# Epsilon of four LayerNorms as a third triple of the aggregated statistics, in a two-layer post-norm network

## What was changed

`bn_aggr` is given three triples in place of two. The third holds count 0, mean 0 and 128 times epsilon as sum of squared deviations; it is written once, by two memsets among VectorE's first instructions, and `bn_stats` fills the other two as before. The 16 additions of epsilon, their buffer and their semaphores are gone; the power reads the variance from `bn_aggr`'s result. Ahead of the first `bn_aggr` VectorE waits for the memsets' semaphore.

```diff
-        stats = sb("stats", [P, 4, BLK, 6])
+        stats = sb("stats", [P, 4, BLK, 9])
         mv = sb("mv", [P, 4, BLK, 2])
-        var_eps = sb("var_eps", [P, 4, BLK])
...
             def root(stage, i):
-                nc.gpsimd.tensor_tensor(rstd[:, stage, i:i + 1], var_eps[:, stage, i:i + 1], minus_half[:, :],
-                                        ALU.pow)._wait_ge(s_eps[stage], i + 1).then_inc(s_root[stage], 1)
+                nc.gpsimd.tensor_tensor(rstd[:, stage, i:i + 1], mv[:, stage, i, 1:2], minus_half[:, :],
+                                        ALU.pow)._wait_ge(s_aggr[stage], i + 1).then_inc(s_root[stage], 1)
...
             v.memset(us[:, :, 0:1], 1.0 / P ** 0.5).then_inc(s_vset, 1)
+            v.memset(stats[:, :, :, 6:8], 0.0).then_inc(s_vset, 1)
+            v.memset(stats[:, :, :, 8:9], P * EPS_LN).then_inc(s_vset, 1)
             v.memset(max_wide[:, :, :, :].rearrange("p q i c -> p (q i c)").bitcast(F32), 0.0).then_inc(s_vset, 1)
...
             def moments(stage, i):
-                v.bn_stats(stats[:, stage, i, :], BRANCH[stage][i][:, 0:P])._wait_ge(s_y[stage], i + 1).then_inc(s_stats[stage], 1)
+                v.bn_stats(stats[:, stage, i, 0:6], BRANCH[stage][i][:, 0:P])._wait_ge(s_y[stage], i + 1).then_inc(s_stats[stage], 1)

             def aggr(stage, i):
+                if (stage, i) == (0, 0):
+                    dve.wait_ge(s_vset, 5)
                 v.bn_aggr(mv[:, stage, i, :], stats[:, stage, i, :])._wait_ge(s_stats[stage], i + 1).then_inc(s_aggr[stage], 1)
-
-            def eps(stage, i):
-                v.tensor_scalar(var_eps[:, stage, i:i + 1], mv[:, stage, i, 1:2], EPS_LN, None, ALU.add)._wait_ge(s_aggr[stage], i + 1).then_inc(s_eps[stage], 1)
...
-            last_ctx_recip(1); last_ctx_norm(1); copy_power(1); moments(0, 0); moments(0, 1); aggr(0, 0); aggr(0, 1)
-            eps(0, 0); eps(0, 1); copy_power(2); moments(0, 2); norm(0, 0); moments(0, 3); norm(0, 1); copy_t(0, 0)
+            copy_power(2); moments(0, 2); norm(0, 0); moments(0, 3); norm(0, 1); copy_t(0, 0)
...
-            moments(3, 1); aggr(3, 1); eps(3, 1); product(2); norm(3, 1); product(3); moments(3, 2); aggr(3, 2)
-            eps(3, 2); moments(3, 3); aggr(3, 3); eps(3, 3); norm(3, 2); norm(3, 3)
+            moments(3, 1); aggr(3, 1); product(2); norm(3, 1); product(3); moments(3, 2); aggr(3, 2)
+            moments(3, 3); aggr(3, 3); norm(3, 2); norm(3, 3)
```

More of the change, by code:

```diff
@@ L291, in build_program @@
         s_aggr = [sem(f"norm_{k}_moments_ready") for k in range(4)]
-        s_eps = [sem(f"norm_{k}_variances_ready") for k in range(4)]
         s_root = [sem(f"norm_{k}_inverse_deviations_ready") for k in range(4)]
@@ L792, in _ @@
             last_ctx_recip(1); last_ctx_norm(1); copy_power(1); moments(0, 0); moments(0, 1); aggr(0, 0); aggr(0, 1)
-            eps(0, 0); eps(0, 1); copy_power(2); moments(0, 2); norm(0, 0); moments(0, 3); norm(0, 1); copy_t(0, 0)
-            aggr(0, 2); aggr(0, 3); eps(0, 2); copy_t(0, 1); copy_power(3); eps(0, 3); norm(0, 2); copy_b(0)
+            copy_power(2); moments(0, 2); norm(0, 0); moments(0, 3); norm(0, 1); copy_t(0, 0)
+            aggr(0, 2); aggr(0, 3); copy_t(0, 1); copy_power(3); norm(0, 2); copy_b(0)
@@ L795, in _ @@
             copy_b(1); norm(0, 3); copy_t(0, 2); copy_b(2); copy_t(0, 3); copy_b(3); moments(1, 0); aggr(1, 0)
-            eps(1, 0); norm(1, 0); moments(1, 1); aggr(1, 1); eps(1, 1); moments(1, 2); norm(1, 1); aggr(1, 2)
-            eps(1, 2); moments(1, 3); norm(1, 2); aggr(1, 3); eps(1, 3); add(0, 0); norm(1, 3); add(1, 0); add(0, 1)
+            norm(1, 0); moments(1, 1); aggr(1, 1); moments(1, 2); norm(1, 1); aggr(1, 2)
+            moments(1, 3); norm(1, 2); aggr(1, 3); add(0, 0); norm(1, 3); add(1, 0); add(0, 1)
@@ L798, in _ @@
             add(2, 0); add(1, 1); add(0, 2); add(3, 0); add(2, 1); add(0, 3); add(1, 2); add(4, 0); add(3, 1)
             add(1, 3); add(2, 2); add(5, 0); add(4, 1); add(2, 3); add(3, 2); add(6, 0); add(5, 1); add(3, 3)
-            add(4, 2); moments(2, 0); add(6, 1); aggr(2, 0); add(4, 3); add(5, 2); eps(2, 0); add(7, 1); add(5, 3)
-            add(6, 2); norm(2, 0); moments(2, 1); add(6, 3); add(7, 2); aggr(2, 1); eps(2, 1); add(7, 3); add(8, 2)
-            norm(2, 1); add(8, 3); moments(2, 2); aggr(2, 2); eps(2, 2); product(0); norm(2, 2); moments(2, 3)
@@ L803, in _ @@
-            aggr(2, 3); eps(2, 3); product(1); norm(2, 3); moments(3, 0); aggr(3, 0); eps(3, 0); norm(3, 0)
-            moments(3, 1); aggr(3, 1); eps(3, 1); product(2); norm(3, 1); product(3); moments(3, 2); aggr(3, 2)
-            eps(3, 2); moments(3, 3); aggr(3, 3); eps(3, 3); norm(3, 2); norm(3, 3)
+            add(4, 2); moments(2, 0); add(6, 1); aggr(2, 0); add(4, 3); add(5, 2); add(7, 1); add(5, 3)
+            add(6, 2); norm(2, 0); moments(2, 1); add(6, 3); add(7, 2); aggr(2, 1); add(7, 3); add(8, 2)
@@ L807, in _ @@
+            norm(2, 1); add(8, 3); moments(2, 2); aggr(2, 2); product(0); norm(2, 2); moments(2, 3)
+            aggr(2, 3); product(1); norm(2, 3); moments(3, 0); aggr(3, 0); norm(3, 0)
+            moments(3, 1); aggr(3, 1); product(2); norm(3, 1); product(3); moments(3, 2); aggr(3, 2)
+            moments(3, 3); aggr(3, 3); norm(3, 2); norm(3, 3)
         @block.tensor
```

## The program it belongs to

```python
def _layernorm(x, axis=-1, eps=1e-05):
    m = jnp.mean(x, axis=axis, keepdims=True)
    v = jnp.var(x, axis=axis, keepdims=True)
    return (x - m) / jnp.sqrt(v + eps)

x = L0_attn_x                               # (8, 512, 128)
x = _layernorm(x + latent_attention(x))     # 16 heads of 8, causal softmax
x = _layernorm(x + low_rank_gelu_mlp(x))    # 128 -> 32 -> 512 -> 32 -> 128
x = _layernorm(x + linear_recurrence(x))    # h = h A^T + x B^T, y = h C^T; A, B, C spectrally normalized
x = _layernorm(x + int_silu_mlp(x))         # gated, hidden 384, weights integer / 127
```

## Where the time went without the edit

| | |
|---|---|
| time, median of 3 (lowest to highest) | 101.28 us (101.11 to 101.57) |
| profiled execution: time, span of the slowest core | 101.42 us, 99.9 us |
| spans of the 8 cores | 98.2 to 99.9 us |
| granted TensorE clock, mean of each core | 0.983 to 1.000 |
| busy: PE, DVE, ACT, POOL | 91.5, 68.2, 53.3, 45.0 us |
| `bn_aggr`, 16 of 128x6 | 2.7 us, 176 ns each |
| addition of epsilon, 16 of 128x1 | 2.4 us, 152 ns each |
| power on GpSimd, 16 of 128x1 | 8.8 us, 551 ns each |

### One profiled run, no edit

The page is one execution under the profiler, slowest core; times in us unless marked ns, Lnnn a source line. Parts: engine busy times, 40 slices in busy tenths (PEclk is TensorE's granted clock), DMA queues, the critical chain, the costliest instruction groups (busy, mean ns, idle before and its releaser), DMA issues.

```text
span 99.9 us, 2428 instructions; the slowest of 8 cores (98.2 to 99.9 us)
## 1 busy us (share of the span) xinstructions
PE 91.5 (92%) x807; PEld 61.2 (61%) x807; DVE 68.2 (68%) x213; ACT 53.3 (53%) x126; POOL 45.0 (45%) x106
## 2 busy tenths in 40 slices
PE   4899989999999999999999777999999999999950
PEld 1352253755767545344354346878879999999940
DVE  3855969997857989998224003896456799876861
ACT  3116655473457858978978496117866710323300
POOL 6400995010895869998987400350233002223230
PEclk9999999999999999999999999999999999999999
DMA  1450375333000000000300000000000000000001
GB/s 13 138 166 24 95 116 67 42 93 150 2 3 8 0 2 5 0 8 1 80 7 0 0 0 0 7 0 0 0 0 7 0 3 0 0 0 7 26 26 53
DMA packets 2787, 2.86 MB, mean 29 GB/s; under 512 B 856, under 2 KB 2232, under 8 KB 2776
## 3 DMA queue, kind: packets, MB, share of 16 engines
q1 hardware_dynamic: 2344, 2.06, 9.3%
q0 software_dynamic: 288, 0.40, 2.0%
q10 hardware_dynamic: 144, 0.26, 0.8%
HBM read 1.64 MB, written 0.26 MB: 19 GB/s over the span
## 4 chain that ended last, share of the span: by engine, by line
PE 60%; POOL 17%; DVE 6%; ACT 5%; issue 5%; DMA 3%; POOLq 1%; ACTq 0%
POOL scales L470 7%; PE bank_s L1196 5%; POOL probs L487 5%; PE bank_s L1157 4%; POOL nrm L459 3%; PE bank_misc L900 3%; DMA w<-w_in 3%; PE bank_s L822 3%; PE bank_s L1206 3%; PE bank_misc L1196 2%; PE bank_s L1113 2%; PE bank_s L958 2%; PE bank_s L1096 2%; PE bank_misc L1142 2%; PE bank_s L832 2%
## 5 line engine op out<-in xcount | busy, mean ns | idle before, releaser
L577 ACT ACTIVATE probs<-bank_s 128x512 f32<-128x512 f32 x40 | 21.7, 597 | 5.3 <-PE bank_s L1011 1.9
L496 POOL TENSOR_TENSOR rstd<-var_eps,minus_half 128x1 f32<-128x1 f32 x16 | 8.8, 551 | 32.3 <-DVE var_eps L755 32.1
L695 DVE TENSOR_REDUCE row_max<-bank_s 128x4 f32<-128x512 f32 x16 | 10.6, 686 | 2.4 <-PE bank_s L980 2.4
L693 DVE TENSOR_REDUCE row_max<-bank_s 128x1 f32<-128x512 f32 x16 | 10.4, 684 | 1.3 <-PE bank_s L980 1.3
L1022 PE MATMUL bank_ctx<-probs,v_aug 128*9 128x512 f32 (+3 forms) x128 | 11.0, 434 | 0.1
L758 DVE TENSOR_SCALAR xn<-bank_s,mv,rstd 128x128 f32<-128x128 f32 x16 | 6.5, 407 | 2.3 <-POOL rstd L496 2.2
L487 POOL TENSOR_SCALAR_AFFINE_SELECT probs<-probs 128x512 f32<-128x512 f32 x12 | 7.5, 632 | 1.3 <-ACT probs L577 1.3
L979 PE MATMUL bank_s<-causal_x,ident_x 64*128 64x256 bf16 (+1 forms) x40 | 7.7, 251 | 0.0
L470 POOL TENSOR_SCALAR scales<-scales,eps_scaled,nrm 3x1 f32<-3x1 f32 x20 | 6.7, 335 | 1.6
L749 DVE BATCH_NORM_STATS2 stats<-bank_s 128x6 f32<-128x128 f32 x16 | 4.7, 296 | 3.5 <-PE bank_s L1106 2.9
L613 ACT ACTIVATE hid<-bank_s,b 128x128 f32<-128x128 f32 x16 | 4.5, 376 | 4.8 <-PE bank_s L1157 4.8
(11 more groups left out here) (210 smaller groups left out, 233.0 us busy)
## 6 DMA issues: line engine op xcount, KB each, us to landing
wi<-wi_in SPq DMA_DIRECT2D x1, 576.0 KB, 4.6
wabc<-wabc_in SPq DMA_DIRECT2D x1, 384.0 KB, 3.4
qk<-parts SPq DMA_DIRECT2D x6, 64.0 KB
qk<-parts POOLq DMA_DIRECT2D x6, 64.0 KB, 4.2
xT<-xT_in ACTq DMA_DIRECT2D x1, 256.0 KB, 3.6
out<-xn SPq DMA_DIRECT2D x4, 64.0 KB, 1.6
qk<-max_rows SPq DMA_DIRECT2D x12, 2.0 KB
w<-w_in SPq DMA_DIRECT2D x1, 80.0 KB, 3.2
```

The source lines that it names most:

```text
L496: nc.gpsimd.tensor_tensor(rstd[:, stage, i:i + 1], var_eps[:, stage, i:i + 1], minus_half[:, :], ALU.pow)._wait_ge(s_eps[stage], i + 1).th ...
L577: nc.scalar.activation(prob_tile(n, kind, pp, u), bank_s2[:, k % 3, :], ACT.Exp, scale=SCALE)._wait_ge(s_s2, k + 1).then_inc(s_exp, 1)
L693: best = v.tensor_reduce(row_max[:, n, FIRST_MAX + 3, pp, u:u + 1], scores, AX_X, ALU.max)
L695: best = v.tensor_reduce(row_max[:, n, 0:THIRDS + 1, pp, u], scores.rearrange("p (t c) -> p t c", c=P), AX_X, ALU.max)
```

## On the chip

About level: a run takes 0.39% less time than it did.

The changed kernel takes 101.09 us in the median of 20 runs, the kernel before 101.48 us in 20 runs beside it: ratio 0.9961, 95% interval 0.9947 to 0.9974, or 0.40 us (0.26 to 0.54). That is inside the forecast range and a real gain, within 0.5%, but about three times the 0.13 us that was forecast.

What follows compares the result with a forecast made beforehand. It took the end to be bound by VectorE and GpSimd waits, the middle by TensorE's dense queue: 101.28 - 0.19 - 0.05 + 0.13 + 0.02 (longer bn_aggr) = 101.19, lowered to 101.15 us; range 100.75 to 101.45.

Steps and rivals of the forecast that it cites:

- The end: After stage 3's last matmuls: both last powers start some 0.19 us earlier without the addition; gain about 0.19 us, in full.
- The first normalizations of stage 0: Stage 0 on VectorE: the normalization at 64.61, behind a matrix-power copy and a bn_stats, moves only by about 0.05 us.
- The start: Prologue on VectorE: two memsets ahead of the write of qk lengthen the chain by 0.12 to 0.2 us; summed as +0.13.
- The middle: The other 12 additions, between the two ends, stand beside a busy TensorE and give nothing.
- what attention might swallow: Later attention, where GpSimd's chain has waits, may swallow part of the start's loss: 101.19 becomes 101.15 us.

## Looking back

### Why the prediction was right on the whole and wrong on the size

**The main cause.** The kernel got faster by 0.40 us of 101.48 (ratio 0.9961) because the power of -0.5 on GpSimd no longer waits for an addition and starts 0.17 to 0.18 us earlier, counted from the statistics ahead of it. This pays in the two places where GpSimd's two powers in a row hold the next step: the first two normalizations of stage 0 (2.01 to 1.85 us from the first statistics to the second normalization) and the last two of the kernel (2.04 to 1.86 us). With the additions left out in these four places alone the ratio was 0.9963 (0.9949 to 0.9977); with them left out in the 12 other places alone it was 1.0002 (0.9993 to 1.0011).

**The end: right.** The prediction had both last powers start 0.19 us earlier without the addition, less 0.02 us for longer aggregations; measured 0.17 us, with `bn_aggr` going from 176 to 188 ns in the mean and by 0.02 us in the tail. With the additions back in VectorE's order, but their results read by nobody, the stretch stayed at 1.86 us and the gain whole: the dependence was the cost, not VectorE's time.

**The first normalizations of stage 0: the step that failed.** The prediction said that they would move by about 0.05 us only, because the first of them, at 64.61 us, comes behind a copy of a matrix power and a bn_stats on VectorE, and the copy waits for matmuls. The copy did move little (from 0.84 to 0.78 us after the first bn_stats). But VectorE's order did not hold the normalizations before; GpSimd's powers did. The first power ended at 64.55 us and the first normalization started at 64.61; both had ended at 65.10 and the second started at 65.14. The recorded durations hide this: the bn_stats ahead, at 64.30 for 0.29 us, seems to end just before 64.61, yet the next operation can start 0.21 us behind it, at 64.51. So 0.10 us of room lay there. With it and the copy's 0.06 the normalizations moved by 0.15 and 0.16 us when the powers started 0.17 earlier. With the additions kept in VectorE's order and their results read by nobody, the copy came no earlier than before, and 0.10 us of the 0.16 remained.

**The start: the term of 0.13 us that was nothing.** The prediction put the two memsets on the path to the first scores, because the chain of waits runs from the memsets through the next VectorE operation, the write of qk, to TensorE. The first reduction of scores came 4.04 us after the same subtraction before and after. With the memsets doubled it was 4.05. The write of qk started 0.06 us later with the memsets, half of what was forecast, and 0.13 with them doubled, and was recorded shorter by nearly as much, so its end stayed within 0.02 us. That the chain runs through the memsets did not make them the cause; what sets that end stays open.

**The middle: right.** Twelve additions beside a busy TensorE were said to give nothing; they gave 0.03 us in the trace of the kernel without them, and no time. In the kernel without any addition, normalizations of the middle start up to 0.44 us earlier, counted from the first bn_stats, but nearly all matmuls behind them only 0.20, of which 0.16 are those of stage 0.

The two errors had the same sign. The terms of the forecast added up to a gain of 0.09 us (101.28 to 101.19, rounded down to 101.15 for what attention might swallow); the stretches of the traces show 0.37. The difference of 0.28 is 0.11 too little in stage 0, 0.13 of loss at the start that never came, and 0.04 between the two ends (30.36 to 30.32), which the prediction did not have. That 101.15 lies so near the measured 101.09 is luck: the forecast started from 101.28, the median of three runs, and the kernel before took 101.48 in 20. From there the same terms give 101.35 to 101.39.

### What to carry to other kernels

A small operation is worth what it adds to a chain across engines that ends a wait, and nothing where its engine has room: here 4 of 16 equal additions made the gain. Before a queue on one engine is said to hide a gain, subtract start times of neighbours, not durations, and look at whether the operation started right behind its neighbour or right behind the other engine's end. Where spans of cores differ and the effect is under half a per cent, compare stretches between two fixed instructions on all cores; outside attention they agreed here to 0.02 us where spans differed by 1.7.

### What the runs showed of the hardware that was not expected

An operation's record can shorten by nearly as much as its start is put off: that of VectorE's write of qk, behind the memsets of the prologue, went from 746 to 684 to 632 ns as its start moved by 0.06 (with the memsets) and 0.13 us (with the memsets doubled), with the end fixed to 0.02 us.

TensorE's granted clock falls on some cores of a run and not on others. In the kernel after, core 1, with TensorE busy all the time since 12.4 us, windows (stretch, sum, busy, granted clock, DMA share, GB/s) show

```profile
32.00:33.00 1.00, 1.00 (x17) 1.00 0.00 0
33.00:34.00 1.00, 1.00 (x9) 0.53 0.00 0
34.00:35.00 1.00, 1.00 (x9) 0.50 0.01 2
35.00:36.00 1.00, 1.00 (x11) 0.50 0.01 2
36.00:37.00 1.00, 1.00 (x17) 0.77 0.00 0
```

so about 3.4 us at 1.2 GHz in place of 2.4. From the first reduction of scores to the first roots on GpSimd such cores took 24.5 to 24.8 us, the others 23.3, in every kernel here: 1.4 us, over three times the gain that was studied. That stretch was therefore left out of the comparison.
